# Rows turned by the host, folded W1 product, gate logits by tokens, early weight splits, and new instruction lists in an eight-core attention and expert block

### What does this kernel compute?

```python
x = L0_attn_x                                   # (4, 2048, 256)
y = layernorm(x)                                # linear attention on y
q = (y @ Wq).reshape(B, L, 8, 32)
F = elu(q) + 1.0
KV = einsum('nshd,nshv->nhdv', F, q / L); Ksum = F.sum(axis=1)
Z = 1.0 / (einsum('nlhd,nhd->nlh', F, Ksum) + 1e-6)
msg = (einsum('nlhd,nhdv,nlh->nlhv', F, KV, Z) * L).reshape(B, L, 256) @ Wm
y = y + layernorm(msg) * g1 + b1
y = y + layernorm(relu(msg @ W1) @ W2) * g2 + b2
x = x + y
h = layernorm(x)                                # 8 experts on h
logits = (h / |h|) @ (sim / |sim|) - sigmoid(gates)
mask = logits > 0, or the top 2 of a row that has none
route = softmax(relu(logits) where mask)
q, k, v = einsum('tc,ecd,te->td', h, {q,k,v}_proj, mask)
a = causal_softmax(q @ k.T / sqrt(128)) @ v
x = x + einsum('td,edc,te->tc', a, o_proj, mask * route)
```

### What does the change do?

The host also gives the rows turned, as `xT_in`. Stage one projects these without a norm: Wq has the mean of its columns' entries taken off, and the row's scale is put on at the copy from PSUM. The copy `q` has a column of ones for each half, so that one product gives KV and the sums of features. The normalised rows are no longer kept; `x` becomes x + norm(x) by one ScalarE step for each tile. The denominators of the first block are made by TensorE.

```diff
...
         def sync(sp):
+            sp.dma_start(wq_raw[:, :, :], t["Wq"]).then_inc(wq_in, 16)
+            for b in range(NB):
+                ...
+                    sp.dma_start(xT(b)[:, :, part], t["xT_in"][:, b, :, part]).then_inc(xT_in[b][k], 16)
+                if b == NB - 1:
+                    sp.dma_start(wm[:, :, :], t["Wm"]).then_inc(wm_in, 16)
+                    sp.dma_start(w1[:, :, :], t["W1"]).then_inc(w1_in, 16)
+                ...
+                    sp.dma_start(x[:, part, :], t["x_in"][:, part, :]).then_inc(x_in[b][k], 16)
...
-                def transposes(b):
-                    pe.wait_ge(lo_ready.sem, lo_ready.at(b - 1))
-                    for half in range(2):
-                        for i in range(TILES):
-                            pe.wait_ge(h_ready.sem, h_ready.at(b, i + 1))
-                            last = pe.transpose(trp[half][:, i * P:(i + 1) * P], h[:, b % 2, i, half * P:(half + 1) * P], ident[:, :])
-                        last.then_inc(transposed.sem, 1)
-                def feature_sums(b):
...
+            def scaled_queries(b, bank):
+                act.wait_ge(scale_steps.sem, scale_steps.at(b))
+                act.wait_ge(q_done.sem, q_done.at(b, bank + 1))
+                ...
+                for i in (2 * bank, 2 * bank + 1):
+                    tile = b * TILES + i
+                    act.activation(q[:, b % 2, i, :, 0:P], q_bank(b, bank)[:, i % 2, :].rearrange("p (h n) -> p h n", h=2), ACT.Copy,
+                                   scale=rstd[:, tile:tile + 1]).then_inc(q_copied.sem, 1)
...
+            def values_keys(b):
+                for i in range(TILES):
+                    pe.wait_ge(feat_ready.sem, feat_ready.at(b, i // 2 + 1))
+                    for half in range(2):
+                        cols = slice(half * P, (half + 1) * P)
+                        last = pe.matmul(kvp[:, half, 0:V1], feat[:, b * TILES + i, cols], q[:, b % 2, i, half, :],
+                                         start=(b == 0 and i == 0), stop=(b == NB - 1 and i == TILES - 1))
...
+            pe.wait_ge(ones_set, 1)
+            keep_warm(7)
+            pe.wait_ge(wq_in, 16)
+            for half in range(2):
+                last = pe.matmul(misc[0][:, 0:C], ones[:, :], wq_raw[:, half, :], start=(half == 0), stop=(half == 1))
+            last.then_inc(wq_sum, 1)
+            keep_warm(7)
+            pe.wait_ge(wq_split, 3)
+            project_q(0)
+            sim_norms()
+            project_q(1)
+            values_keys(0)
+            project_q(2)
+            fold_weights(0)
+            values_keys(1)
+            project_q(3)
+            values_keys(2)
+            fold_weights(1)
+            turn_features()
+            values_keys(3)
+            fold_weights(2)
```

The raw expert weights have buffers of their own and are all loaded in stage one; two of the eight low parts are made by GpSimd. The message of block 0 is centred by VectorE (`centre_message`) and scaled by ScalarE, and its rows are normalised by VectorE (`normal_x1`), where both were ScalarE's with an offset from GpSimd. The gate gives logits by tokens:

```diff
-                    for hf in range(2):
-                        pe.matmul(lgT_bank, t["sn"][:, hf, :], h2T_lo[:, b % 2, hf, :], start=(hf == 0), stop=False)
-                        last = pe.matmul(lgT_bank, t["sn"][:, hf, :], h2T_hi[:, b % 2, hf, :], start=False, stop=(hf == 1))
-                    last.then_inc(lgT_done.sem, 1)
-                def gate_transpose(b):
-                    pe.wait_ge(lgT_copied.sem, lgT_copied.at(b))
-                    for i in range(N):
-                        last = pe.matmul(lg_bank[:, i * E:(i + 1) * E], lgT[:, i * P:(i + 1) * P], t["stack"][0:2 * E, :], start=True, stop=True)
+                for i in range(N):
+                    cols = slice(i * P, (i + 1) * P)
+                    out = lg_bank[:, i * 2 * E:(i + 1) * 2 * E]
+                    for hf in range(2):
+                        pe.matmul(out, h2T_lo[:, b % 2, hf, cols], t["sn"][:, hf, :], start=(hf == 0), stop=False)
+                        last = pe.matmul(out, h2T_hi[:, b % 2, hf, cols], t["sn"][:, hf, :], start=False, stop=(hf == 1))
```

The router compares each pair of experts once instead of twice. All lists of stage two are new, with one more list for block 1, and stage three has a list of its own for each engine:

```diff
-PE_START = """message hidden:0 hidden:1 f_transpose+1 mlp:0 mlp:1 message+1 hidden+1:0 h2_transpose hidden+1:1 gate
-    gate_transpose expert:0 expert:1 expert:2 expert:3 mlp+1:0 mlp+1:1 expert:4 expert:5 f_transpose+2 expert:6
-    ...
+PE_START = """hidden:0 hidden:1 message f_transpose+1 mlp:0 mlp:1 hidden+1:0 hidden+1:1 message+1 mlp+1:0 h2_transpose mlp+1:1
+    gate expert:0 f_transpose+2 expert:1 expert:2 expert:3 hidden+2:0 expert:4 hidden+2:1 message+2 expert:5
+    ...
-PE_PLAN = """expert:0 hidden+2:0 hidden+2:1 expert:1 expert:2 qk_transpose-1 expert:3 expert:4 expert:5 message+2 mlp+2:0
-    h2_transpose+1 expert:6 expert:7 mlp+2:1 expert:8 gate+1 expert:9 gate_transpose+1 expert:10 expert:11
-    f_transpose+3 expert:12 expert:13 expert:14 expert:15"""
+PE_PLAN = """hidden+2:0 hidden+2:1 expert:0 expert:1 qk_transpose-1 expert:2 expert:3 expert:4 message+2 expert:5
+    h2_transpose+1 expert:6 mlp+2:0 mlp+2:1 expert:7 expert:8 gate+1 expert:9 expert:10 expert:11 expert:12
+    f_transpose+3 expert:13 expert:14 expert:15"""
...
-    BY_VECTOR = (0, 2, 4, 6, 7)
-    BY_POOL = (1, 3, 5)
+    BY_POOL = [(1, 3, 5)] * (PAIRS - 1) + [(0, 2, 4)]
+    BY_VECTOR = [tuple(r for r in range(STEPS) if r not in by) for by in BY_POOL]
```

The three stages return their engines' programs, and one block of code runs them one after the other; the border between stages is replaced by waits for what a step needs:

```diff
+            stages = [stage1(nc, t, sems), stage2(nc, t, sems)]
+        stages.append(stage3(nc, t, sems))
+        with nc.Block() as block:
+            @block.tensor
+            def _(pe):
+                for stage in stages:
+                    stage["tensor"](pe)
```

More of the change, by code:

```diff
@@ L688, in stage2 @@
     COVERS = range(BLOCKS + 1)
+    first = t["first"]
     with ExitStack() as st:
-        c = Ctx(nc, st, "b_")
+        c = Ctx(nc, st, "b_", sems)
         fz = c.sb("fz", [P, N, C])
@@ L1381, in slot_chunks @@
+POOL_ATTEND = """out:2:4 out:0:7 split:0 out:0:2 split:1 split:2 out:1:4 split:3 sums:0 out:0:0 out:2:7 out:0:1 out:0:3 out:0:5
+    out:3:6 out:1:1 out:2:6 out:1:3 out:3:3 sums:1 out:1:2 out:3:1 out:1:5 out:2:1 out:2:0 out:3:7 out:2:2 out:0:6
+    out:1:6 out:2:3 out:1:0 out:1:7 out:2:5 out:0:4 out:3:5 out:3:0 out:3:2 out:3:4"""
 def slot_chunks(slot):
@@ L1400, in stage3 @@
     wo_raw, csum = t["wo_raw"], t["csum"]
+    second = t["second"]
+    LAST = second["blocks"] - 1
     GROUPS = SLOTS // TILES
@@ new lines, in run, with sync @@
+        def run(text, steps):
+            for name, _, parts in plan(text):
+                steps[name](*parts)
+        def sync(sp):
+            for p in range(PAIRS):
+                sp.wait_ge(summed.sem, summed.at(p))
+                first = own_tile(2 * p)
+                own = x1[:, first:first + 4, :].rearrange("p (s two) c -> p s two c", two=2)[:, :, 0, :]
+                sp.dma_start(t["out"][:, 2 * p:2 * p + 2, :], own).then_inc(stored, 16)
+            sp.wait_ge(stored, 16 * PAIRS)
@@ new lines, in gpsimd, with weights, split, out @@
+        def gpsimd(pool):
+            def weights(j):
+                slots = slice(j * TILES, (j + 1) * TILES)
+                pool.wait_ge(rsum_ready.sem, rsum_ready.at(j))
+                pool.tensor_tensor(rsum[:, 1, slots], rsum[:, 0, slots], t["minus_one"][:, 0:TILES], ALU.pow).then_inc(rinv_ready.sem, 1)
+                pool.wait_ge(rinv_ready.sem, rinv_ready.at(j))
+                pool.tensor_tensor(weight[:, slots, :], own_tiles(route, j),
+                                   rsum[:, 1, slots].unsqueeze(2).to_broadcast([P, TILES, E]), ALU.mult).then_inc(weight_ready.sem, 1)
+            def split(q):
+                part = quarter(q)
+                pool.wait_ge(wo_high.sem, wo_high.at(q))
+                pool.tensor_tensor(wo_lo[:, part], wo_raw[:, part], wo_hi[:, part].bitcast(F32), ALU.subtract).then_inc(wo_low.sem, 1)
+            def out(p, r):
+                if r in BY_POOL[p]:
+                    acc = x1[:, own_tile(step(p, r)[0]), :]
+                    for e in range(2):
+                        n = 2 * BY_POOL[p].index(r) + e
+                        pool.wait_ge(scaled.sem, scaled.at(p, n + 1))
+                        pool.wait_ge(added.sem, added.at(p, n))
+                        pool.tensor_tensor(acc, acc, term[:, p % 2, n, :], ALU.add).then_inc(added.sem, 1)
+            run(POOL_ATTEND, dict(split=split, sums=weights, out=out))
@@ new lines, in scalar, with split, exp, turn @@
+        def scalar(act):
+            def split(q):
+                part = quarter(q)
+                if q == 0:
+                    act.wait_ge(second["expert_done"].sem, second["expert_done"].at(LAST))
+                act.wait_ge(t["wo_in"], 16)
+                act.activation(wo_hi[:, part], wo_raw[:, part], ACT.Copy).then_inc(wo_high.sem, 1)
+            def exp(k):
+                s, ch, w, lead, _ = chunk(k)
+                if lead:
+                    act.wait_ge(nmax_ready.sem, nmax_ready.at(LATE.index(s)))
+                act.activation(probs(s)[:, ch * BLOCK:ch * BLOCK + w], S[k % 4][:, 0:w], ACT.Exp,
+                               bias=nmax[:, s:s + 1], scale=SCALE, accum_out=csum[:, s, ch:ch + 1]).then_inc(exp_done.sem, 1)
+            def turn(j, u):
```

(157 more changed lines are left out.)

1902 lines of the change are left out of this document (922 added, 980 removed).

### What does the profiler show before the change?

How to read it: one execution, slowest core, us unless ns; L and a number is a source line. 1 busy time by engine, 2 the same in 40 slices (tenths; PEclk the granted TensorE clock), 3 DMA queues, 4 the chain that set the end, 5 groups by cost and what they waited for, 6 DMA issues and landing times. The chain is left out here.

```text
span 345.8 us, 7263 instructions; the slowest of 8 cores (340.9 to 345.8 us)
## 1 busy us (share of the span) xinstructions
PE 296.8 (86%) x1972; PEld 275.1 (80%) x1972; DVE 240.3 (69%) x625; ACT 122.6 (35%) x275; POOL 170.8 (49%) x297
## 2 busy tenths in 40 slices
PE   0595979664967999999999999999999969899993
PEld 0474966564866899999999999999999957679872
DVE  3479494555785587867877857768777857777565
ACT  0367541332242223241142042231323166565441
POOL 3086950567566745745665566445603024453054
PEclk9999898996998799999999999999999998999999
DMA  5991111005000000000000000000000000000101
GB/s 123 284 230 44 45 45 47 0 1 169 0 2 2 0 3 3 0 0 4 2 0 3 0 2 3 2 2 1 2 1 0 2 0 5 0 30 2 34 0 61
DMA packets 5158, 9.97 MB, mean 29 GB/s; under 512 B 768, under 2 KB 2432, under 8 KB 4992
## 3 DMA queue, kind: packets, MB, share of 16 engines
q1 hardware_dynamic: 5120, 9.52, 9.8%
HBM read 8.47 MB, written 1.05 MB: 28 GB/s over the span
## 5 line engine op out<-in xcount | busy, mean ns | idle before, releaser
L104 PE MATMUL b_X<-w_lo,b_h2T_hi 128*128 128x384 f32 (+1 forms) x256 | 81.7, 319 | 2.4 <-ACT b_acc L1037 1.7
L104 PE MATMUL b_X<-w_hi,b_h2T_hi 128*128 128x384 f32 (+1 forms) x256 | 79.1, 309 | 0.0
L104 PE MATMUL b_X<-w_hi,b_h2T_lo 128*128 128x384 f32 (+1 forms) x256 | 79.1, 309 | 0.0
L1215 DVE SCALAR_TENSOR_TENSOR b_acc<-b_X,b_mask,b_acc 128x384 f32<-128x384 f32 x112 | 59.1, 545 | 19.8 <-PE b_X L104 16.5
L104 PEld LDWEIGHTS b_X<-w_lo,b_h2T_hi 128*128 128x128 f32 x256 | 48.2, 188 | 4.1 <-issue 3.6
L104 PEld LDWEIGHTS b_X<-w_hi,b_h2T_hi 128*128 128x128 f32 x256 | 48.2, 188 | 0.2
L104 PEld LDWEIGHTS b_X<-w_hi,b_h2T_lo 128*128 128x128 f32 x256 | 48.2, 188 | 0.0
L891 POOL TENSOR_SCALAR b_ve<-b_mv 128x2 f32<-128x2 f32 x24 | 7.4, 307 | 48.7 <-DVE b_mv L1118 48.0
L1558 POOL TENSOR_TENSOR x<-x,c_term 128x256 f32<-128x256 f32 x24 | 17.7, 737 | 26.2 <-ACT c_term L1596 23.9
L104 PE MATMUL b_F<-w_lo,b_hid_hi 128*128 128x256 f32 x56 | 17.0, 304 | 3.5 <-DVE b_hid_lo L1138 3.5
L893 POOL TENSOR_TENSOR b_rstd<-b_ve,minus_half 128x2 f32<-128x2 f32 x24 | 18.1, 754 | 3.6
(11 more groups left out here) (274 smaller groups left out, 870.5 us busy)
## 6 DMA issues: line engine op xcount, KB each, us to landing
w_raw<-Wkvq SPq DMA_DIRECT2D x8, 384.0 KB, 7.2
x<-x_in SPq DMA_DIRECT2D x8, 256.0 KB, 7.7
wo_raw<-Wo SPq DMA_DIRECT2D x1, 1024.0 KB, 6.9
out<-x SPq DMA_DIRECT2D x4, 256.0 KB, 2.5
wo_raw<-W SPq DMA_DIRECT2D x1, 512.0 KB, 8.5
a_w_raw<-W SPq DMA_DIRECT2D x1, 512.0 KB, 8.1
w_raw<-Wq SPq DMA_DIRECT2D x1, 256.0 KB, 5.2
a_wm<-Wm SPq DMA_DIRECT2D x1, 256.0 KB, 6.6
```

The costliest lines, as they stand in the source:

```text
L104: last = eng.matmul(out, a, b, start=(begin and i == 0), stop=(end and i == n - 1))
L1215: dve.scalar_tensor_tensor(out=acc[:, b % 2, i, 0:w], in0=X[k % 4][:, 0:w], scalar=mask[:, b % 2, i, e:e + 1], in1=acc[:, b % 2, i, 0:w], ...
```

### What were the times without the change?

| what | value |
|---|---|
| time, median of 2 runs | 349.65 us (346.9 to 352.4) |
| the profiled execution: its own time, and its span | 347.33 us, 345.8 us |
| spans of the 8 cores | 340.9 to 345.8 us |
| mean granted clock of TensorE, by core | 0.964 to 0.977 |
| busy: TensorE, its weight loads | 296.8 us (86%), 275.1 us (80%) |
| busy: VectorE, GpSimd, ScalarE | 240.3, 170.8, 122.6 us |
| moved by DMA | 9.97 MB |

### Did it help?

The kernel now needs 10.9% less time.

| what | before | after |
|---|---|---|
| median time in the comparison | 352.4 us (10 runs) | 310.88 us (11 runs) |
| ratio, with its 95% interval | | 0.8906 (0.8854 to 0.8958) |
| profiled execution: its time, its span | 347.33 us, 345.8 us | 309.83 us, 308.3 us |
| busy: TensorE, VectorE, GpSimd, ScalarE | 296.8, 240.3, 170.8, 122.6 us | 285.0, 227.0, 166.8, 122.1 us |
| moved by DMA | 9.97 MB | 12.06 MB |

Some executions of either kernel were disturbed; the ratio leaves them out, and so do all times from here on, by which the changed kernel takes 308.84 us (median of 8). Applied to the profiled time before, it is a gain of 0.1094 x 347.33 = 38.0 us; the two spans differ by 37.5 us. The forecast was 322 us (310 to 337), a gain of 27 us.

A forecast was written before the change was run, and what follows sets the result against it. TensorE was taken as the bound from 120 us on, with gains ahead of that and behind the last product: 15 (stage one) + 5 (start of stage two) + 4 (borders) + 3 (end) = 27 of 349.65 us, so 322 us, 310 to 337.

The forecast's parts named there:

- dense stretch: From 120 us on, where TensorE is busy 174.81 of 180 us: should gain at most a few us.
- stage one: Before stage two: projection some 4 us earlier, 11 us more off the stage; stage two begins near 48, gain 15.
- start of stage two: Between 63 and 120 us: a shorter chain of one block's norms, gate and router gives about 5 us.
- stage three to its last product, with its border: At the border after stage two: one block of code instead of three saves 1.9 us, by the view of waits.
- end, behind the last product: Behind the last product, four GpSimd additions precede the last sum; giving the last steps to VectorE saves about 3 us.
- 2 MB more of rows: Stage one: the rows come twice, 2 MB more, which keeps the gain of 15 us from being larger.
- two norms: Start of stage two: two norms go from GpSimd to VectorE, part of the about 5 us there.
- the gate's trip: Start of stage two: the gate loses a trip over ScalarE and TensorE, part of the about 5 us there.
- two router operations: Start of stage two: the router loses two operations, part of the about 5 us there.
- Borders: Between stages: one block of code instead of three saves 2.33 us ahead of stage two and 1.9 at the next.
- The way to a slower kernel: Steady stretch: VectorE late with expert sums, 4 us TensorE waiting in eight blocks, start's gain halved: 362 us; slower 0.05.

### Why was the prediction right in direction and 11 us too careful?

The main cause: TensorE reaches its dense stretch (from block 3 on) at 145.88 instead of 177.34 us, 31.5 of the 37.5 us. 17 of these were won in stage one, mostly because the rows come turned from the host: with them normalised and turned on the chip again, the kernel took 321.49 us instead of 308.84. 14.5 were won at the start of stage two, chiefly by the new order of the engines' lists: with the order of before, block 0 took 33.1 us again instead of 25.2. The forecast had 5 us there; that is where it fell short.

| part | forecast | by the profiles | what one part put back costs |
|---|---|---|---|
| stage one, with its border | 15 + 2.3 | 17.0 | rows turned on the chip 12.65 us; sums of features 3.9; both borders 5.5 |
| start of stage two, to block 3 | 5 | 14.5 | start lists in the old order at most 20 to 21 (by estimate 7 to 11); block 0's norms 2 to 3 there, 1.7 in the end |
| dense stretch | a few at most | 1.4 | |
| stage three to its last product, with its border | 1.9 | 4.3 | in the 5.5 above |
| end, behind the last product | 3 | 0.4 | |
| in all | 27 | 37.5 | |

**Stage one: right.** The forecast was that the projection starts 4 us earlier, that stage two begins near 48 us, and that the border ahead of it gives 2.3 more. The first product of stage two came at 46.15 instead of 63.10. The split between start and stage was off: the first projection came 8.5 us earlier (17.98 to 9.50) and the rest gained as much. With the normalising and the transposes put back, and Wq loaded behind the first rows, stage two began at 58.28 us, and the kernel took 321.49 us, 12.65 more. With the separate sums of features put back it took 312.74 us, 3.9 more. By medians over the eight cores these two and the border delay stage two by 10.9, 2.7 and 1.1 us, 14.7 of 17.1; the rest (order of loads, warm-up products) was not undone. The forecast's remark that 2 MB more of rows hold the gain back is not shown, but fits the chain of waits of the changed kernel (start us, length us, what):

```profile
12.01 17.10 DMA x<-x_in
...
33.07 2.02 PE a_kvp L568 x16
```

One load of rows landed at 29.11 us, and TensorE waited 1.69 us for the features behind it. No kernel with another order of loads was run.

**Start of stage two: the term that failed, 5 us against 14.5.** The forecast priced the steps that the change shortens: two norms, the gate's trip, two router operations. It didn't price the order. In the kernel before, the turn of block 0's normed rows (TensorE's transpose, ahead of the gate) stood ahead of half of block 1's hidden layer and of all of its second layer, and TensorE waited at it (its timeline):

```profile
82.34 1.09 PE L1288 MATMUL b_F<-ident,b_u 128*128 128x128 f32 x4 [6.61 <-ACT b_u L1013]
83.08 0.56 PE L104 MATMUL b_X<-qT_lo,gw_hi 128*128 128x256 f32 x1
```

The second line is that half of the hidden layer. The first half, with the same input, had run at 74.15 us, so it could have run in the gap. The changed list puts block 1's hidden layer, messages and half of its second layer ahead of the turn. With the start lists in the old order and all shortened steps kept, block 0 took 33.1 us again and the kernel 334.05 us; with three late steps of ScalarE moved to the front it took 329.83, some 20 us more than the changed kernel. Both runs also carry waits that neither kernel has, so this is more than the order is worth; taking these waits out leaves an estimate of 7 to 11 us. With only block 0's two norms put back on their old engines the start of stage two grew by 2 to 3 us, and the kernel's 310.55 us lie within the spread. So the 14.5 us are chiefly, not wholly, order.

Block 0's 7.5 us (32.76 to 25.24) can be cut at the turn and at TensorE's first product of the gate. From the first product of stage two to the turn: 19.24 us before, 17.67 after. Turn to gate: 4.02 and 3.34. Gate to first masked sum: 9.50 and 4.23. So 5.3 of the 7.5 us lie between the gate and the masked sum, though only a trip over ScalarE and TensorE and two operations of the router went. Here is VectorE's timeline in the kernel before:

```profile
89.01 1.29 DVE L1170 TENSOR_TENSOR b_logit<-b_lg,sig 128x16 f32<-128x16 f32 x1
...
90.62 1.38 DVE L1175 TENSOR_TENSOR b_atleast<-b_logit 128x128 f32<-128x128 f32 x1
...
93.63 0.78 DVE L1194 SCALAR_TENSOR_TENSOR b_gated<-b_logit,b_top 128x16 f32<-128x16 f32 x1
...
94.59 1.07 DVE L1202 SCALAR_TENSOR_TENSOR b_mask<-b_logit,b_fallback 128x16 f32<-128x16 f32 x1
```

and GpSimd's beside it:

```profile
88.98 1.29 POOL L905 TENSOR_TENSOR b_u<-b_u,g1b 128x512 f32<-128x512 f32 x1 [2.32 <-ACT b_u L1005]
90.48 1.37 POOL L909 TENSOR_TENSOR x<-x,b_u 128x512 f32<-128x512 f32 x1 [0.20 <-POOL b_u L905]
93.32 1.05 POOL L876 TENSOR_TENSOR b_fz<-feat,b_z 128x512 f32<-128x512 f32 x1 [1.48 <-DVE b_z L1093]
94.33 1.29 POOL L881 TENSOR_TENSOR x<-x,b 128x512 f32<-128x512 f32 x1
```

Each of the four long VectorE operations starts while a GpSimd addition or product runs and ends within 0.15 us of its end (90.30 and 90.27, 92.00 and 91.85, 94.41 and 94.37, 95.66 and 95.62). Together they take 4.52 us; their medians over the eight blocks add to 0.86. In the changed kernel GpSimd runs nothing of 512 columns between 65.74 and 71.45 us, and VectorE's router runs through:

```profile
68.53 0.36 DVE L1274 SCALAR_TENSOR_TENSOR b_logit<-b_lg,b_rnorm,sig 128x8 f32<-128x8 f32 x2
...
69.00 0.29 DVE L1294 TENSOR_TENSOR b_above<-b_logit 128x128 f32<-128x128 f32 x1
...
70.52 0.17 DVE L1316 SCALAR_TENSOR_TENSOR b_gated<-b_logit,b_top 128x16 f32<-128x16 f32 x1
...
71.00 0.17 DVE L1324 SCALAR_TENSOR_TENSOR b_mask<-b_logit,b_fallback 128x16 f32<-128x16 f32 x1
```

With the old start lists back three of the router's operations were long again (1.45 us instead of 0.36, 1.07 instead of 0.29, 0.72 instead of 0.17). So about 3.7 us of block 0's gain (4.52 less 0.86, an estimate) are an effect of GpSimd's list on another engine, which the forecast did not see; no run put back GpSimd's list alone. The Trainium skill, "SBUF — State Buffer", section "Who interferes with whom", states that a VectorE instruction with two inputs in SBUF contends with a GpSimd instruction that reads SBUF, and calls the ports that they share an exclusive lock. These rows agree with it: each of the four has two inputs and ended with GpSimd's.

The other 7.0 us come in blocks 1 to 3: 2.2 are less idle time of TensorE, 4.8 less busy time for nearly the same number of products (546 and 544). Part of the latter is clock. Between the first masked sums of blocks 0 and 1 TensorE stood idle 4.9 us before, two waits of 1.31 and 2.52 us among them, and its granted clock then fell to 0.50 of 2.4 GHz (112 to 115 us), 0.90 over the window. After the change it was idle 2.9 us at a clock of 1.00, and did 198 products in 26.24 us where it had done 184 in 27.96. In block 0 the clock gained nothing (0.90 before, 0.86 after): there a wait of 2.81 us is left ahead of the turn, and the clock stood at 0.50 from 62 to 66 us. The forecast quoted a clock of 0.88 for the start, but its 5 us had no term for it.

**Borders: right, but priced low.** The forecast was 4 us for both, the idle time that TensorE showed at them. With three blocks of code back (and the last turn of keys back in stage two) the kernel took 314.29 us, 5.5 more, and stage three took 66.80 us, as before the change (66.70), against 62.10. The share of the second border was larger than its wait of 1.9 us had shown: 4.7 us there, and 1.6 at the first. The wait also costs clock behind it: with the border back the granted clock was 0.58 in the 3 us behind the first scores, and 1.00 there without it.

**End: wrong, 3 us against 0.4.** The forecast read "the last product ends at 335.74" off the last TensorE piece of the chain of waits. The chain leaves TensorE there, but TensorE goes on. The timeline of the kernel before has its last product at

```profile
339.58 0.39 PE L104 MATMUL c_T<-c_wo_hi,c_oT_lo 128*128 128x512 f32 x1
```

which ends at 339.97, 3.0 us ahead of the last sum at 342.96; after the change it is 302.80 and 305.42, 2.6 us. There were no 7 us to shorten: of the five GpSimd additions that the chain shows behind 335.74 us, four began while products still ran.

**The way to a slower kernel did not come.** It was VectorE late with the expert sums. TensorE waited 1.2 us for such a sum once, in block 1, and the dense stretch, where it waited for nothing, takes 100.32 us, 1.4 less.

### What carries over to other kernels?

Price a chain at the start of a pipeline by what stands behind its waits in the in-order lists: the idle time at one step (6.6 us here) can go to ready work of the next block without any step of the chain becoming shorter. Price a wait above its length where the clock falls behind it: here two borders with waits of 2.2 and 2.3 us cost 5.5. Before counting operations of a chain, compare each operation's longest time with its median, and look at what the neighbouring engine ran meanwhile: here four operations with medians of 0.86 us in all took 4.52. And read the time between the last product and the end from the timeline of the engine, not from the last piece that the chain shows.

### What was not expected of the hardware?

VectorE's operations on SBUF were held up by GpSimd's even where the VectorE operation was tiny: a 128x16 operation with a median of 0.18 us took 1.07 while GpSimd added 128x512 elements. In stage one the kernel before shows it in VectorE's timeline at larger size: the same four normalising steps took

```profile
10.41 1.38 DVE L345 TENSOR_SCALAR a_h<-x,a_mv,a_rstd 128x256 f32<-128x256 f32 x4
...
25.45 3.48 DVE L345 TENSOR_SCALAR a_h<-x,a_mv,a_rstd 128x256 f32<-128x256 f32 x4
```

the second time beside GpSimd's addition of the residual, which ran from 26.09 to 28.46 us. In the kernel with the rows turned on the chip again, where ScalarE did the residual instead, three groups of four took 1.38 us each.

A load behind others was slow: one of 512 KB of rows took 17.10 us from its issue, with the DMA engines 0.98 busy at 239 GB/s between 12 and 29.1 us.

A border between blocks of code cost TensorE 2.2 and 2.3 us of plain waiting, and two cost 5.5 us of the kernel's time; part of the rest is clock, which was 0.50 from 47.7 to 51 us, behind the first border, in the kernel that has them back.
